# A macaron block on one core: projections in other steps, wide query blocks in another order

## The chip, the cores and the metric

One core of a Trainium2 chip runs the whole program in one launch. The metric is device time in microseconds (us), the median over runs of the same program. Beside it stands one profiled execution, whose trace the rows below come from.

## The reference

`x` is 4 sequences of 1024 tokens of 128 numbers. Three residual stages follow each other: half a gated feed-forward of a layernorm of `x`, an attention stage, and the same half feed-forward again. The attention stage is what the change touches:

```python
h = silu(x @ W1.T + b1) @ W2.T + b2
q, k, v = split(h @ Wg.T + bg, 3)             # 16 heads of 64
dots = einsum('bhid,bhjd->bhij', q, k) * 64 ** -0.5
dots = where(j >= i + 64, -inf, dots)         # a token sees 64 - 1 ahead
out = softmax(dots) @ v
return out @ Wo.T + bo
```

All arithmetic is fp32. The products of q, k and of the scores are made in the kernel from a high and a low part of each operand, three products each.

## The kernel before

The program has three phases: feed-forward, attention, feed-forward. Attention is a loop over 32 **turns**; a turn is one sequence and one pair of heads. The first turn is written out apart, 30 turns run in a loop two by two, and the last is written out apart.

A turn has eight **steps** c = 0 to 7, one for each block of 128 queries. Which block q stands at which step is the list `at_step`. A block q sees (q + 1) x 128 + 64 keys, at most 1024, so `width` runs from 192 (q = 0) to 1024 (q = 7). Narrow blocks (q = 0 to 3) stand at even steps and wide blocks (q = 4 to 7) at odd ones.

What a block goes through, and on which engine:

- `score` on TensorE (L983): the scores of both heads into four PSUM banks, two for each head. For a wide block that follows one of at most 512 keys, the half behind key 512 comes first and doesn't wait for the step before; the rest waits until the exps of the step before are done (`exped`), since they read the same banks.
- `row_max` on VectorE: adds the mask (L737), then makes the two negated row maxima (L742).
- `exps` on ScalarE (L547): exp of both heads with the row sums. Its end lets the next score go on.
- `invert` on VectorE (L747): the reciprocals of the sums. `normalise` on GpSimd (L450, L452) multiplies the rows.
- `turn` on TensorE (L1005), three steps later (`T_LAG`): 128x128 transposes, in groups of four to a bank. The copies out of the bank are `take`: ScalarE's (L555) or VectorE's (L754), by `taker`. At an odd step's block the third group is VectorE's.
- `attend` on TensorE (L1022, L1027): for two steps together, at steps 5, 7, 1 and 3. ScalarE copies the result (`attention_out`, L562), TensorE multiplies it by the output weights (`output`, L963, at steps 6, 0, 2 and 4), VectorE adds that to the residual (`add_output`, L772).

Six **jobs** project h for this or the next turn, each 512 columns into one PSUM bank that all jobs share (`MISC`): v0 and v1 (L904, copied out by VectorE, L761), and k0, k1, q0, q1 (L909). Of a k or q job ScalarE writes the high part (`queries_keys`, L469), then VectorE the low part (`queries_keys_low`, L682). The next job on TensorE waits until VectorE is done with the bank (`misc_read`). `JOBS` says at which step a job stands.

Every engine works through its own list in order. On TensorE a step is: score, the first two groups of transposes, the job, then the third and fourth group with `attend` or `output`. On VectorE it is: `row_max`, the takes, a v copy, `invert`, `add_output`, a k or q low part. On ScalarE it is: takes of the first two groups, `exps`, the other takes and `attention_out`, a k or q high part.

Of the kernel before, what the change touches and what calls it, by code (L numbers as in the profile page):

```python
# [36 lines left out]
def macaron(nc, x, w1t, b1, w2t, b2, wqkvt, bqk, bv, wot, bo, wgatet, wupt, wdownt, out):  # L37
# [13 lines left out]


    STEPS = N // P
    at_step = [0, 7, 2, 6, 1, 5, 3, 4]
    width = [min(q * P + P + WINDOW, N) for q in at_step]

    fulls = [w // P for w in width]
# [11 lines left out]

    OUTPUTS = {6: "o0", 0: "o1", 2: "o2", 4: "o3"}  # L70

    JOBS = {1: "v0", 2: "k0", 3: "v1", 4: "k1", 5: "q0", 6: "q1"}
    FIRST = {"k0": 4, "k1": 5, "q0": 6, "q1": 3}
    JOB_ORDER = list(JOBS.values())

# [11 lines left out]
    with ExitStack() as ctx:  # L87
# [374 lines left out]
        def _(act):  # L462
# [101 lines left out]
            def step(c, i, r, carry=True, more=True):  # L564

                ti, tc = back(i, c, T_LAG)
                turning = carry or c >= T_LAG
                mine = [g for g in range(groups[tc]) if turning and taker(tc, g) == 0]
                for g in mine:
                    if g < 2:  # L570
                        take(tc, g, ti)
                exps(c, i)
                if c in ATTEND_AT and (carry or c >= PV_LAG):
                    for g in mine:
                        if g >= 2:
                            take(tc, g, ti)
                    attention_out(ATTEND_AT[c], i if c >= PV_LAG else i - 1)
                job = JOBS.get(c, "none")
                if job[0] in "kq" and runs(job, carry, more):
                    queries_keys(job, job_turn(job, i), 1 - r if job_turn(job, 0) else r)  # L580
                if c not in ATTEND_AT or not (carry or c >= PV_LAG):
                    for g in mine:
                        if g >= 2:
                            take(tc, g, ti)
# [26 lines left out]
        def _(dve):  # L611
# [175 lines left out]
            def step(c, i, r, carry=True, more=True):  # L787

                ti, tc = back(i, c, T_LAG)
                turning = carry or c >= T_LAG  # L790
                row_max(c, i)
                for g in range(groups[tc]):
                    if turning and taker(tc, g) == 1:
                        take(tc, g, ti)
                job = JOBS.get(c, "none")
                if job[0] == "v":
                    evict(job, i, r, carry, more)
                invert(c, i)
                if c in OUTPUTS:
                    evict(OUTPUTS[c], i, r, carry, more)  # L800
                if job[0] in "kq":
                    evict(job, i, r, carry, more)

            queries_keys_low("q0", 0, 0, FIRST["q0"])
# [28 lines left out]
        def _(pe):  # L833
# [202 lines left out]
            def step(c, i, r, carry=True, more=True):  # L1036
# [2 lines left out]
                turning = carry or c >= T_LAG  # L1039
                attending = c in ATTEND_AT and (carry or c >= PV_LAG)  # L1040

                score(c, i, r)
                if turning:
                    turns_of(tc, ti, (0, 1))
                job = JOBS.get(c, "none")
                if c in JOBS and runs(job, carry, more):
                    k = JOB_ORDER.index(job)
                    earlier = [name for name in JOB_ORDER[:k] if runs(name, carry, more)]
                    name, t = (earlier[-1], i) if earlier else (JOB_ORDER[-1], i - 1)
                    misc_read(name, job_turn(name, t))  # L1050
                    if not carry and k == 0:
                        done(pe, pa.h, "h", CHUNKS - 1)
                    project(job, job_turn(job, i), 1 - r if job_turn(job, 0) else r)
                if turning and attending:
                    turns_of(tc, ti, (2, 3))
                if attending:
# [2 lines left out]
                    output(OUTPUTS[c], job_turn(OUTPUTS[c], i))  # L1059
                if turning and not attending:  # L1060
                    turns_of(tc, ti, (2, 3))

            pe.wait_ge(pa.x1.sem, pa.x1.after("x", CHUNKS - 1))
            for c in range(STEPS):
# [50 lines left out]
```

## Time and profile before

| | us |
|---|---|
| median of 3 runs (1318.96 to 1320.58) | 1320.19 |
| the profiled execution | 1320.85 |
| its span in the trace | 1319.1 |
| TensorE busy in the span | 1265.0 (96%) |
| GpSimd busy | 1152.7 (87%) |
| VectorE busy | 935.2 (71%) |
| ScalarE busy | 848.0 (64%) |

Busy is the time in which an engine executes an instruction by the profile. Some 1.8 us of the profiled execution lie outside the span.

### The profile page before, as it was taken

To read this page: it belongs to the slowest core of one execution; us is meant where nothing else is said; L and a number is where in the kernel's file an instruction comes from. 1 tells how busy PE (TensorE), PEld (TensorE's weight loads), DVE (VectorE), ACT (ScalarE), POOL (GpSimd) and SP (SyncE) were. 2 spreads that over 40 slices of the span, in tenths; PEclk is the share of its full clock that TensorE was granted. 3 is DMA by queue.
4 is the path that set the end of the run, shared out by engine and by line. 5 is a ranking of instruction groups with operands and counts; after the bars stand their busy time and mean duration, and the time that the engine had idled before them with its cause. 6 is when DMAs were issued, how large, how long until landed. Compare 5 with 4: busy or idle time off the path is not lost.

```text
span 1319.1 us, 35417 instructions
## 1 busy us (share of the span) xinstructions
PE 1265.0 (96%) x11374; PEld 1003.0 (76%) x11374; DVE 935.2 (71%) x2126; ACT 848.0 (64%) x1898; POOL 1152.7 (87%) x1086
## 2 busy tenths in 40 slices
PE   6988999999999999999999999999999999999998
PEld 5856777777777777777777777777777777777777
DVE  6856777777677777777677776777776777777755
ACT  3655666666666666666666666666666667666642
POOL 6838999999999999999999999999999999999983
PEclk9997999999999999999999999999999999999999
DMA  4242112111122111111112112111111121120001
GB/s 138 85 152 98 46 46 65 65 46 58 65 65 65 65 65 55 35 65 65 54 51 65 65 65 65 65 63 29 62 65 62 42 65 65 65 65 7 8 17 49
DMA packets 80962, 80.22 MB, mean 61 GB/s; under 512 B 38049, under 2 KB 65314, under 8 KB 80930
## 3 DMA queue, kind: packets, MB, share of 16 engines
q1 hardware_dynamic: 80930, 79.82, 18.6%
q8 instruction: 17, 0.28, 0.1%
q14 instruction: 15, 0.12, 0.0%
HBM read 47.13 MB, written 8.39 MB: 42 GB/s over the span
## 4 chain that ended last, share of the span: by engine, by line
PE 68%; issue 13%; DVE 9%; ACT 5%; POOL 2%; SPq 1%; DMA 1%; DVEq 1%; ACTq 0%; POOLq 0%
PE banks L1005 18%; PE banks L1022 15%; PE banks L983 15%; PE banks L909 5%; DVE negmax L742 5%; PE banks L963 3%; PE banks L874 3%; PE banks L1027 3%; ACT probs L547 3%; DVE banks L737 2%; PE banks L904 2%; ACT qt L469 2%; PE banks L866 1%; PE banks L867 1%; POOL probs L450 1%
## 5 line engine op out<-in xcount | busy, mean ns | idle before, releaser
L450 POOL TENSOR_SCALAR probs<-probs,recips 128x256 f32<-128x256 f32 (+7 forms) x512 | 881.0, 1724 | 106.0 <-DVE recips L747 106.0
L555 ACT ACTIVATE probst<-banks 128x512 f32<-128x512 f32 (+2 forms) x512 | 266.6, 547 | 275.9 <-PE banks L1005 275.9
L547 ACT ACTIVATE probs<-banks,negmax 128x320 f32<-128x320 f32 (+7 forms) x512 | 400.9, 790 | 65.0 <-DVE negmax L742 56.2
L742 DVE TENSOR_REDUCE negmax<-banks 128x1 f32<-128x320 f32 (+7 forms) x512 | 393.9, 811 | 31.8 <-PE banks L983 3.9
L1005 PE MATMUL banks<-ident,probs 128*128 128x128 f32 x2304 | 331.2, 280 | 2.0 <-DVE probst L754 1.3
L983 PE MATMUL banks<-kt,qt 64*128 64x512 f32 (+4 forms) x2496 | 303.3, 369 | 29.2 <-ACT probs L547 29.2
L1005 PEld LDWEIGHTS banks<-ident,probs 128*128 128x128 f32 x2304 | 250.4, 141 | 82.5 <-issue 74.4
L1022 PE MATMUL banks<-probst,vs 128*64 128x128 f32 (+1 forms) x3328 | 278.2, 317 | 0.1
L983 PEld LDWEIGHTS banks<-kt,qt 64*128 64x128 f32 x2496 | 192.3, 186 | 92.5 <-ACT probs L547 49.3
L1022 PEld LDWEIGHTS banks<-probst,vs 128*64 128x64 f32 x3328 | 201.3, 137 | 72.1 <-issue 22.3
L452 POOL TENSOR_SCALAR ends<-probs,recips 128x64 f32<-128x64 f32 x448 | 197.2, 440 | 0.0
L754 DVE COPY probst<-banks 128x512 f32<-128x512 f32 (+2 forms) x224 | 132.6, 592 | 91.0 <-PE banks L1005 91.0
L737 DVE TENSOR_TENSOR banks<-banks,mask 128x128 f32<-128x128 f32 (+2 forms) x480 | 119.4, 292 | 84.1 <-PE banks L983 84.0
L909 PE MATMUL banks<-xth,wsplit 128*128 128x512 f32 x372 | 118.1, 425 | 0.0
L547 ACT ACTIVATION_READ_ACCUMULATOR probs<-banks,negmax 128x1 f32 x512 | 104.3, 204 | 0.0
L747 DVE RECIPROCAL recips<-sums 128x2 f32<-128x2 f32 x256 | 41.5, 162 | 76.7 <-ACT probs L547 72.1
L963 PEld LDWEIGHTS banks<-wo_sb,attn 128*128 128x128 f32 x512 | 74.3, 191 | 9.1 <-ACT attn L562 0.7
L963 PE MATMUL banks<-wo_sb,attn 128*128 (+1 forms) x512 | 78.0, 274 | 0.5 <-ACT attn L562 0.5
L562 ACT ACTIVATE attn<-banks 128x256 f32<-128x256 f32 x128 | 49.2, 384 | 43.1 <-PE banks L1027 41.2
L682 DVE SCALAR_TENSOR_TENSOR qt<-banks,bslot,qt 128x512 fp32r<-128x512 f32 x64 | 47.8, 747 | 40.1 <-ACT qt L469 40.1
L904 PE MATMUL banks<-wslot,hslot 128*128 128x128 f32 x512 | 71.6, 283 | 0.0
L1027 PE MATMUL banks<-probst,vh 128*64 128x128 f32 x896 | 70.7, 273 | 0.0
(72 smaller groups left out, 1041.6 us busy)
## 6 DMA issues: line engine op xcount, KB each, us to landing
xth<-h_split SPq DMA_DIRECT2D x62, 512.0 KB, 4.1
hslot<-h_sb SPq DMA_DIRECT2D x32, 512.0 KB, 3.1
wsplit<-w_split SPq DMA_DIRECT2D x31, 256.0 KB, 4.5
vh<-vs SPq DMA_DIRECT2D x64, 112.0 KB, 2.3
h_split<-qt SPq DMA_DIRECT2D x16, 256.0 KB, 2.2
wslot<-in_wqkvt SPq DMA_DIRECT2D x32, 64.0 KB, 2.5
w_split<-kt SPq DMA_DIRECT2D x4, 512.0 KB, 4.2
y<-xres SPq DMA_DIRECT2D x8, 256.0 KB, 2.3
```

Source lines behind the costliest of these rows:

```text
L450: last = nc.gpsimd.tensor_scalar(here, here, recips[:, c, h:h + 1], None, ALU.mult)
L452: last = nc.gpsimd.tensor_scalar(ends[c][:, half(h)], probs[c][:, h, fulls[c] * P:width[c]], recips[:, c, h:h + 1], None, ALU.mult)
L547: nc.scalar.activation(probs[c][:, h, :], src, ACT.Exp, bias=negmax[:, c, h:h + 1], accum_out=sums[:, c, h:h + 1]).then_inc(exped.sem, 1)
L555: nc.scalar.activation(probst[c // 2 % 2][:, 4 * g:4 * g + w, c % 2 * P:(c % 2 + 1) * P], banks[:, TRANSPOSED[g % 2], 0:w * P].rearrange(" ...
L737: last = nc.vector.tensor_tensor(here, here, hidden, ALU.add)
L742: nc.vector.tensor_reduce(negmax[:, c, h:h + 1], rows[:, h, 0:hi], AX.X, ALU.max, negate=True).then_inc(maxed.sem, 1)
L754: nc.vector.tensor_copy(probst[c // 2 % 2][:, 4 * g:4 * g + w, c % 2 * P:(c % 2 + 1) * P], banks[:, TRANSPOSED[g % 2], 0:w * P].rearrange( ...
L909: last = mm(bank, wsplit[:, "qk".index(kind), sw, :], hsplit[sh][:, j * BANK:(j + 1) * BANK], start=t == 0, stop=t == 2)
L963: last = mm(banks[:, ATTEND, (2 + b) * P:(3 + b) * P], attn[:, j, b * P:(b + 1) * P], w, start=True, stop=True)
L983: last = mm(banks[:, SCORE[h] + b, 0:z - a], qt[r][sq][half(h), at_step[c] * P:(at_step[c] + 1) * P], kt[r][sk][half(h), a:z], start=t == ...
L1005: last = nc.tensor.transpose(banks[:, TRANSPOSED[g % 2], (t - 4 * g) * P:(t - 4 * g + 1) * P], block, ident[:])
L1022: last = mm(banks[half(h), ATTEND, q], vs[r][:, kb, half(h)], probst[p % 2][:, 2 * kb + h, q], start=(kb == 0), stop=False, skip_group_che ...
```

## The change

`at_step` puts the wide blocks in the order 6, 7, 4, 5 (it was 7, 6, 5, 4); the narrow ones stay. Each job but q1 stands at another step: v0 at step 0, k0 at 1, v1 at 2, k1 at 3, q0 at 4, and q1 at 6 as before. On TensorE the jobs q0 and q1 are issued at the end of their step (`AT_END`), behind the last transposes and just ahead of the next score; k0 and k1 now stand in steps with an `attend`. ScalarE makes the high part of k0 and k1 right behind the exps of their step, and that of q0 and q1 at the start of the next step. VectorE makes the low part in the next step: of k0 ahead of `row_max`, of k1, q0 and q1 right behind it.

```diff
--- before.py
+++ after.py
@@ -51,7 +51,7 @@
 
 
     STEPS = N // P
-    at_step = [0, 7, 2, 6, 1, 5, 3, 4]
+    at_step = [0, 6, 2, 7, 1, 4, 3, 5]
     width = [min(q * P + P + WINDOW, N) for q in at_step]
 
     fulls = [w // P for w in width]
@@ -69,7 +69,12 @@
 
     OUTPUTS = {6: "o0", 0: "o1", 2: "o2", 4: "o3"}
 
-    JOBS = {1: "v0", 2: "k0", 3: "v1", 4: "k1", 5: "q0", 6: "q1"}
+    JOBS = {0: "v0", 1: "k0", 2: "v1", 3: "k1", 4: "q0", 6: "q1"}
+
+    AT_END = {4, 6}
+
+    REST_FIRST = ("k0",)
+    REST_LATER = ("k1", "q0", "q1")
     FIRST = {"k0": 4, "k1": 5, "q0": 6, "q1": 3}
     JOB_ORDER = list(JOBS.values())
 
@@ -566,18 +571,27 @@
                 ti, tc = back(i, c, T_LAG)
                 turning = carry or c >= T_LAG
                 mine = [g for g in range(groups[tc]) if turning and taker(tc, g) == 0]
+
+                def high(job):
+
+                    if job[0] in "kq" and runs(job, carry, more):
+                        queries_keys(job, job_turn(job, i), 1 - r if job_turn(job, 0) else r)
+
+                if c - 1 in AT_END:
+                    high(JOBS[c - 1])
                 for g in mine:
                     if g < 2:
                         take(tc, g, ti)
                 exps(c, i)
+                if c % 2:
+                    high(JOBS.get(c, "none"))
                 if c in ATTEND_AT and (carry or c >= PV_LAG):
                     for g in mine:
                         if g >= 2:
                             take(tc, g, ti)
                     attention_out(ATTEND_AT[c], i if c >= PV_LAG else i - 1)
-                job = JOBS.get(c, "none")
-                if job[0] in "kq" and runs(job, carry, more):
-                    queries_keys(job, job_turn(job, i), 1 - r if job_turn(job, 0) else r)
+                if c not in AT_END and c % 2 == 0:
+                    high(JOBS.get(c, "none"))
                 if c not in ATTEND_AT or not (carry or c >= PV_LAG):
                     for g in mine:
                         if g >= 2:
@@ -788,7 +802,12 @@
 
                 ti, tc = back(i, c, T_LAG)
                 turning = carry or c >= T_LAG
+                rest = JOBS.get(c - 1, "none")
+                if rest in REST_FIRST:
+                    evict(rest, i, r, carry, more)
                 row_max(c, i)
+                if rest in REST_LATER:
+                    evict(rest, i, r, carry, more)
                 for g in range(groups[tc]):
                     if turning and taker(tc, g) == 1:
                         take(tc, g, ti)
@@ -798,7 +817,7 @@
                 invert(c, i)
                 if c in OUTPUTS:
                     evict(OUTPUTS[c], i, r, carry, more)
-                if job[0] in "kq":
+                if job[0] in "kq" and job not in REST_FIRST + REST_LATER:
                     evict(job, i, r, carry, more)
 
             queries_keys_low("q0", 0, 0, FIRST["q0"])
@@ -1039,11 +1058,10 @@
                 turning = carry or c >= T_LAG
                 attending = c in ATTEND_AT and (carry or c >= PV_LAG)
 
-                score(c, i, r)
-                if turning:
-                    turns_of(tc, ti, (0, 1))
                 job = JOBS.get(c, "none")
-                if c in JOBS and runs(job, carry, more):
+
+                def run_job():
+
                     k = JOB_ORDER.index(job)
                     earlier = [name for name in JOB_ORDER[:k] if runs(name, carry, more)]
                     name, t = (earlier[-1], i) if earlier else (JOB_ORDER[-1], i - 1)
@@ -1051,6 +1069,13 @@
                     if not carry and k == 0:
                         done(pe, pa.h, "h", CHUNKS - 1)
                     project(job, job_turn(job, i), 1 - r if job_turn(job, 0) else r)
+
+                given = c in JOBS and runs(job, carry, more)
+                score(c, i, r)
+                if turning:
+                    turns_of(tc, ti, (0, 1))
+                if given and c not in AT_END:
+                    run_job()
                 if turning and attending:
                     turns_of(tc, ti, (2, 3))
                 if attending:
@@ -1059,6 +1084,8 @@
                     output(OUTPUTS[c], job_turn(OUTPUTS[c], i))
                 if turning and not attending:
                     turns_of(tc, ti, (2, 3))
+                if given and c in AT_END:
+                    run_job()
 
             pe.wait_ge(pa.x1.sem, pa.x1.after("x", CHUNKS - 1))
             for c in range(STEPS):
```

Three places in the lists of the loop's turn. On VectorE, at the passage from step 0 to step 1, before (the copy of a third group of transposes, the reciprocals of step 0, the output's addition, the mask of step 1):

```order
L754 COPY probst<-banks 128x4x128
L746 ISA
L747 RECIPROCAL recips<-sums 128x2
L769 REGISTER_ALU
L770 ISA
L772 ISA
L772 TENSOR_TENSOR xres<-banks,xres 128x2x128
L732 REGISTER_ALU
L737 TENSOR_TENSOR banks<-banks,mask 128x64 x2
```

and now (L768 is the take, L775 the copy of v0, L761 the reciprocals, L786 the addition, L751 the mask):

```order
L768 COPY probst<-banks 128x3x128
L774 ISA
L775 COPY vs<-banks 128x512
L760 ISA
L761 RECIPROCAL recips<-sums 128x2
L783 REGISTER_ALU
L784 ISA
L786 ISA
L786 TENSOR_TENSOR xres<-banks,xres 128x2x128
L746 REGISTER_ALU
L751 TENSOR_TENSOR banks<-banks,mask 128x128 x2
```

The copy of v0 (`vs`), which stood behind `row_max` and the take of step 1, now stands between step 0's take and its reciprocals; step 1's masks are those of q = 6 (two of 128 columns) and no longer of q = 7 (two of 64).

On VectorE, at the passage from step 2 to step 3, before:

```order
L754 COPY probst<-banks 128x3x128
L746 REGISTER_ALU
L747 RECIPROCAL recips<-sums 128x2
L769 REGISTER_ALU
L770 REGISTER_ALU
L772 ISA
L772 TENSOR_TENSOR xres<-banks,xres 128x2x128
L680 ISA
L682 SCALAR_TENSOR_TENSOR kt<-banks,bslot,kt 128x512
L732 REGISTER_ALU
L737 TENSOR_TENSOR banks<-banks,mask 128x128 x2
```

and now:

```order
L768 COPY probst<-banks 128x4x128
L774 REGISTER_ALU
L775 COPY vs<-banks 128x512
L760 REGISTER_ALU
L761 RECIPROCAL recips<-sums 128x2
L783 REGISTER_ALU
L784 REGISTER_ALU
L786 ISA
L786 TENSOR_TENSOR xres<-banks,xres 128x2x128
L746 REGISTER_ALU
L751 TENSOR_TENSOR banks<-banks,mask 128x64 x2
```

The low part of k0 behind the addition is gone, the copy of v1 has come in behind the take, and the take has four blocks where it had three.

On TensorE, from the first transposes of step 4 to the score of step 5, before (L909 is k1, L963 the output):

```order
L1005 MATMUL banks<-ident,probs 128x128 x8
L953 REGISTER_ALU
L909 MATMUL banks<-xth,wsplit 128x512 x3
L960 REGISTER_ALU
L963 MATMUL banks<-wo_sb,attn 128x128 x2
L1005 MATMUL banks<-ident,probs 128x128 x4
L998 REGISTER_ALU
L1005 MATMUL banks<-ident,probs 128x128 x4
L983 MATMUL banks<-kt,qt 128x320 x6
```

and now (L928 is q0, L982 the output, L1024 a transpose, L1002 the score):

```order
L1024 MATMUL banks<-ident,probs 128x128 x8
L979 REGISTER_ALU
L982 MATMUL banks<-wo_sb,attn 128x128 x2
L1024 MATMUL banks<-ident,probs 128x128 x4
L1017 REGISTER_ALU
L1024 MATMUL banks<-ident,probs 128x128 x2
L1024 MATMUL banks<-ident,ends 128x128
L970 REGISTER_ALU
L928 MATMUL banks<-xth,wsplit 128x512 x3
L1002 MATMUL banks<-kt,qt 128x192 x6
```

The projection has gone from behind the first two groups to the end of the step, and it is q0, whose bank is freed by VectorE's low part of k1 in the same step.

## Rows read from the trace of the kernel before

**Rows 1.** 30 turns, last turn: length; busy PE, PEld, DVE, ACT, POOL; clock; DMA.
```profile
131.80:1217.51 1085.71, 1063.75 (x9994) 844.05 (x9992) 782.23 (x1681) 736.40 (x1680) 993.45 (x900) 1.00 0.18 57
1217.51:1251.76 34.25, 33.09 (x324) 25.96 (x322) 23.90 (x56) 22.04 (x52) 32.36 (x29) 1.00 0.03 8
```

**Rows 2.** The same view: one turn, a row for each of its steps.
```profile
602.29:604.90 2.61, 2.61 (x25) 2.31 (x23) 1.27 (x5) 1.79 (x6) 2.26 (x2) 1.00 0.00 0
604.90:610.84 5.94, 5.94 (x63) 4.77 (x62) 5.17 (x10) 3.76 (x10) 4.56 (x8) 1.00 0.00 0
610.84:614.13 3.29, 3.29 (x26) 2.67 (x25) 1.66 (x4) 2.18 (x6) 3.29 (x2) 1.00 0.00 0
614.13:620.05 5.92, 5.68 (x52) 4.07 (x52) 4.96 (x10) 3.87 (x9) 5.40 (x5) 1.00 0.00 0
620.05:623.74 3.69, 3.69 (x30) 3.19 (x31) 1.86 (x6) 2.58 (x8) 3.34 (x3) 1.00 0.52 173
623.74:629.00 5.26, 5.26 (x59) 4.14 (x58) 4.40 (x10) 3.40 (x7) 5.14 (x6) 1.00 0.13 34
629.00:633.74 4.74, 4.25 (x37) 3.46 (x35) 3.23 (x6) 3.67 (x9) 4.61 (x3) 1.00 0.11 18
633.74:638.42 4.68, 4.68 (x53) 3.50 (x54) 3.63 (x9) 3.27 (x7) 4.51 (x6) 1.00 0.72 262
```

**Rows 3.** TensorE's timeline (start, length, work, [idle before, releaser]): the score of step 7.
```profile
633.74 1.29 PE L983 MATMUL banks<-kt,qt 64*128 64x192 f32 x12 [0.49 <-ACT probs L547]
```

**Rows 4.** VectorE's timeline in that turn, from step 2's take to step 3's maxima.
```profile
614.24 0.56 DVE L754 COPY probst<-banks 128x384 f32<-128x384 f32 x1 [0.68 <-PE banks L1005]
614.71 0.16 DVE L747 RECIPROCAL recips<-sums 128x2 f32<-128x2 f32 x1
614.98 0.42 DVE L772 TENSOR_TENSOR xres<-banks,xres 128x256 f32 x1
615.32 0.74 DVE L682 SCALAR_TENSOR_TENSOR kt<-banks,bslot,kt 128x512 fp32r<-128x512 f32 x1
615.98 0.49 DVE L737 TENSOR_TENSOR banks<-banks,mask 128x128 f32<-128x128 f32 x2
616.59 2.22 DVE L742 TENSOR_REDUCE negmax<-banks 128x1 f32<-128x960 f32 x2
```

**Rows 5.** VectorE's timeline: step 1's masks, maxima and copy of v0, step 4's maxima.
```profile
606.05 0.35 DVE L737 TENSOR_TENSOR banks<-banks,mask 128x64 f32<-128x64 f32 x2
...
606.59 2.36 DVE L742 TENSOR_REDUCE negmax<-banks 128x1 f32<-128x1024 f32 x2 [0.19 <-PE banks L983]
...
609.46 0.68 DVE L761 COPY vs<-banks 128x512 f32<-128x512 f32 x1
...
621.45 0.89 DVE L742 TENSOR_REDUCE negmax<-banks 128x1 f32<-128x320 f32 x2
```

**Rows 6.** ScalarE's timeline: the high part of k0.
```profile
614.53 0.71 ACT L469 ACTIVATE kt<-banks,bslot 128x512 fp32r<-128x512 f32 x1
```

**Rows 7.** TensorE's weight loads in that turn, around v0 and k0, behind k1 and q0.
```profile
607.31 0.97 PEld L904 LDWEIGHTS banks<-wslot,hslot 128*128 128x128 f32 x8
...
608.20 0.14 PEld L1005 LDWEIGHTS banks<-ident,ends 128*128 128x128 f32 x1
...
612.46 0.53 PEld L909 LDWEIGHTS banks<-xth,wsplit 128*128 128x128 f32 x3
...
613.04 0.64 PEld L963 LDWEIGHTS banks<-wo_sb,attn 128*128 128x128 f32 x4
...
623.74 0.97 PEld L983 LDWEIGHTS banks<-kt,qt 64*128 64x128 f32 x12 [0.17 <-issue]
...
626.67 1.94 PEld L1022 LDWEIGHTS banks<-probst,vs 128*64 128x64 f32 x32 [0.36 <-issue]
```

**Rows 8.** TensorE's timeline in the last turn: scores of steps 6 and 7.
```profile
1242.57 1.30 PE L983 MATMUL banks<-kt,qt 64*128 64x64 f32 x12
...
1247.07 1.30 PE L983 MATMUL banks<-kt,qt 64*128 64x192 f32 x12 [0.83 <-ACT probs L547]
```

## The prediction

> **What bounds the kernel now.** I read the busy time by stage first. The 30 turns of the loop last 1085.71 us, 36.19 each, and TensorE is busy for 1063.75 of them, 98% [rows 1]. GpSimd follows with 993.45, 33.1 a turn: a floor, but 3 us below. So nearly all that any order can win is TensorE's idle time, which I looked for next by cutting one turn (36.13 us) at the starts of its eight scores [rows 2]: TensorE is busy all the time but in step 3 (5.68 of 5.92) and step 6 (4.25 of 4.74). The reader is to see that in these two steps alone the next score comes late, and TensorE's timeline says for what: score 7 waits 0.49 us for the exps of step 6 [rows 3], and the one of step 4 in the same way 0.24. Together 0.73 us a turn, 22 us over 30 turns.
>
> Then I followed the waits back. In step 3 ScalarE waits for VectorE's maxima, and VectorE is late since a fixed series stands ahead of its mask [rows 4]: the take (released only when the last transposes of step 2 are done, 0.11 us after score 3 began at 614.13), the reciprocals, the output's addition, the low part of k0, the masks, the maxima, exps, and score 4 at 620.05. From the take's start that is 5.81 us. In step 6 the low part of q0 stands ahead of the mask in the same way. The last turn shows what happens without it, as no k or q is projected there: step 6 lasts from 1242.57 to 1247.07, 4.50 us instead of 4.74 [rows 2, 8]. It still waits, for ScalarE's takes now stand ahead of the exps.
>
> **What the change adds, removes and moves.** The blocks, takes, transposes and attends are the same over a turn, as are the jobs, so TensorE's work changes only at the seams. I go by steps, by what ends last in each. Names: T is the start of a step's score.
>
> *Steps 0 and 2*, 2.61 + 3.29 before [rows 2], were bounded by TensorE, and are so again. v0 comes to step 0 and v1 to step 2, each 0.89 (from L904's first load at 607.31 to the next tile's at 608.20), k0 leaves step 2, 0.58 (612.46 to 613.04) [rows 7]. Step 2 gets the two transposes that step 0 loses. Sum 5.90 + 0.89 + 0.89 - 0.58 = 7.10.
>
> *Step 1.* The lists show that VectorE now does, ahead of step 1's mask, exactly what it did ahead of step 3's: a take of three blocks, reciprocals, the addition, a copy of 512 columns, then the masks and maxima of the same block, q = 6. The v0 copy, 0.68 where it stood before [rows 5], takes the place of the low part, 0.74 [rows 4]: 0.06 less. TensorE issues the three transposes last in step 0, so the take starts 0.11 after T again. Step 1 therefore lasts 0.11 + 5.81 - 0.06 = 5.86, where it had 5.94 and TensorE for its bound. TensorE has less to do there now: k0 for v0 is -0.31, and the score is shorter. From 5.94 less 0.31 the chain ends last by 0.23 or more.
>
> *Step 3* has this chain too: v1's copy in the place of k0's low part, and now the block q = 7. Its maxima take 2.36 instead of 2.22, its masks, of 64 columns instead of 128, 0.35 instead of 0.49 [rows 4, 5]: these two cancel. The take has a block more, but its group ends before the last transpose; I count nothing for that. So 5.86 again, against 5.92 before, with a TensorE that has about as much to do as before.
>
> *Step 4.* k1 leaves it (-0.58, as k0) and a transpose with it (at most 0.14 [rows 7], I take 0.10), so TensorE comes to the end of the step, where q0 now stands, 2.84 after T (3.69 - 0.68, less the 0.17 that the score's first load idles behind a transpose, at 623.74 [rows 7]). q0 needs the shared bank, and VectorE makes the low part of k1 behind the maxima: these end at 621.45 + 0.89, 2.29 after T [rows 5], and 0.74 later, 3.03, the bank is free. So q0 waits about 0.2: this is a wait that was not there. Behind it stand the score of step 5 and all of TensorE. Then the projection itself: 0.58 if the next load may begin as the output's did (613.04), but 0.89 if it must wait as the attend's load did behind q0 (0.53 of loads and 0.36 of idle) [rows 7]. The score's tiles are 64 rows high, the attend's are 64 columns wide, the projection's and the output's are whole; so a change of the tile's shape separates the two cases, and I take 0.89. Step 4: 3.05 + 0.89 = 3.94, between 3.42 (no wait, 0.58) and that.
>
> The Trainium skill (TensorEngine Tiling (Array Packing), Key Properties) says that changing the tiling mode drains TensorE, which speaks against putting q0 and q1 directly ahead of a score. The idle 0.36 behind q0 agrees [rows 7]. By that rule the sum is the one below; without a drain here it would be 9 us less.
>
> *Steps 5 and 7*, 5.26 + 4.68. Their scores and attends only trade places (704 and 832 columns, the attends with q = 7 and q = 6), q0 leaves (-0.89), and the attend begins behind transposes (the same 0.17). Sum 9.22. The low parts of q0 and q1 stand behind the maxima and delay only a take, whose block is wanted a step later.
>
> *Step 6.* No low part ahead of the mask: 4.50 as in the last turn. q1 now fills part of what was idle.
>
> Edits that I cost at nothing: the low part of k0 ahead of step 2's maxima. ScalarE makes the high part behind the exps of step 1 (0.71 [rows 6]) and VectorE the low part, 0.74; so step 2's mask starts up to 0.5 late. Its exps were done when the reciprocals began at 614.71 [rows 4], 3.87 after T, and now at 4.37. What hides it is that score 3 begins at 3.8 with its upper half, which needs no exps of step 2; the score lasts 1.65 (604.90 to the maxima at 606.59 [rows 5]), so its lower half is due at 4.6. If the cover is gone, step 2 gains what is over. v1 waits for the same low part, and comes 1.62 after T (as k0's load at 612.46 [rows 7]), when that is just done. The DMA that loads the next turn's parts is released by q1 at the end of step 6 and wanted by k0 in step 1, a step earlier than before; a whole step 7 and 0 lie between. GpSimd's 33.1 fits as before.
>
> Sum: 7.10 + 5.86 + 5.86 + 3.94 + 9.22 + 4.50 = 36.48, against 36.13: +0.35 a turn, 10.5 us over 30 turns. In the last turn (34.25) the v copies come into the same places: I estimate +1.3, between 0 and 1.7. The first turn, which waits for DMA of the feed-forward's end, I leave at 0, between -1 and 1. The profiled execution had 1320.85, so 1332.65; it lay 0.66 above the median, so 1332.
>
> So the waits that the change removes are real, about 0.24 in step 6 and the low part in step 3, but step 3's place is taken by the v1 copy, step 1 gets the same chain, and TensorE gets a wait and a drain more in step 4.
>
> **Rivals.** *VectorE is not late after all (faster).* If what stands ahead of the mask in steps 1 and 3 is done in time and k1's low part too, TensorE sets these steps: before it was busy 5.94 + 5.68 in steps 1 and 3 [rows 2], less 0.31 for k0 in the place of v0 is 11.31, where I have 11.72; and step 4 loses its 0.2. The turn is 35.87, -0.26, so 1320 - 8 + 1 = 1313. For it: VectorE is busy 72% of the time [rows 1]. It decides from a mask that starts 0.2 earlier than I have it in steps 1 and 3. Against it: the take waits for transposes at the end of the step before, which no list moves. *Nothing changes.* If there is no drain behind q0 (step 4 at 3.63), or if VectorE's pause from the reciprocals' start to the addition's, 0.27 [rows 4], is nearer 0.12 in steps 1 and 3, the turn is 36.48 - 0.3 = 36.18, and with the last turn the time is 1318 to 1323. For it: the lists show register work in that pause, which may run ahead. Against it: the same list stood there before. *More waits.* If step 2's cover fails too, v1 and score 3 wait 0.3: 36.78, so 1341.
>
> **How the numbers follow.** I give the forecast (1324 to 1338) 0.55, no change 0.15, faster 0.21, more waits 0.09. A measurement of this kernel tells about 0.2% (2.6 us) from no change. By the same cases: faster 0.22, within 0.2% 0.13, slower 0.65. The range that leaves out no more than 2 in 10 goes from 1311 to 1343: into the faster case, whose waits can only be removed in part, and past the last one.
>
> **What would show it.** In the changed profile, cut at the scores: steps 0 and 2 together near 7.1; steps 1 and 3 near 5.9 each, with the score behind them waiting for exps and VectorE's take, copy, reciprocals, addition and mask without a pause; a TensorE wait for VectorE's low part ahead of q0 near 0.2 and idle weight loads between q0 and the score; step 6 near 4.5. A step 1 of 5.5 would prove me wrong, and so would a score that starts right behind q0.

## The result and the profile after

The changed kernel takes 1316.70 us, the median of 11 runs (1314.95 to 1318.92). The kernel before had 1318.96 beside it, also over 11 runs (1317.63 to 1321.70). The ratio is 0.998 (0.9972 to 0.9988): a gain of about 0.2%, at the edge of what can be told from no change. The forecast was 1332, slower. The time lies in its range, but the likeliest case and the sign were wrong.

The profiled execution took 1315.37 us, with a span of 1313.5. These are its busy times, which answer to the table of the kernel before: TensorE gained a percent of the span, the shares of the others stand where they were.

```profile
PE 1267.9 (97%) x11374; PEld 992.6 (76%) x11374; DVE 934.8 (71%) x2126; ACT 838.6 (64%) x1898; POOL 1152.1 (88%) x1086
```

The stages of the changed kernel follow, with the columns of [rows 1]: the first turn, the 30 turns of the loop, the last turn, and the first 8 us behind it.

```profile
95.05:130.38 35.33, 28.93 (x229) 21.14 (x228) 24.65 (x52) 21.96 (x50) 28.41 (x26) 0.90 0.25 87
130.38:1209.64 1079.26, 1067.45 (x9993) 834.25 (x9992) 782.12 (x1681) 727.53 (x1680) 993.17 (x900) 1.00 0.18 58
1209.64:1244.70 35.06, 33.02 (x323) 26.16 (x321) 23.34 (x53) 21.87 (x52) 32.87 (x30) 1.00 0.03 8
1244.70:1253.00 8.30, 6.23 (x46) 4.81 (x46) 4.91 (x28) 2.34 (x5) 7.98 (x9) 0.79 0.01 2
```

The loop lasts 1079.26 instead of 1085.71 [rows 1], 35.97 a turn instead of 36.19. The last turn lasts 0.81 longer. Of one turn the eight steps look so (columns as in [rows 2]):

```profile
598.12:601.32 3.20, 3.20 (x32) 2.93 (x30) 1.12 (x4) 2.27 (x7) 3.09 (x3) 1.00 0.06 17
601.32:606.96 5.64, 5.51 (x53) 4.14 (x53) 4.79 (x10) 2.86 (x6) 4.11 (x6) 1.00 0.00 0
606.96:610.66 3.70, 3.70 (x31) 3.23 (x31) 2.46 (x6) 3.18 (x9) 3.35 (x3) 1.00 0.00 0
610.66:616.38 5.72, 5.59 (x51) 3.82 (x50) 4.32 (x9) 3.27 (x9) 5.72 (x6) 1.00 0.00 0
616.38:620.28 3.90, 3.90 (x29) 3.02 (x29) 3.03 (x9) 3.29 (x9) 3.60 (x3) 1.00 0.54 175
620.28:624.75 4.47, 4.47 (x57) 3.58 (x57) 3.76 (x8) 2.94 (x6) 4.47 (x5) 1.00 0.11 31
624.75:629.25 4.50, 4.42 (x37) 3.47 (x36) 2.55 (x5) 2.96 (x8) 4.50 (x5) 1.00 0.00 0
629.25:634.03 4.78, 4.78 (x53) 3.60 (x53) 4.05 (x9) 3.48 (x7) 4.27 (x5) 1.00 0.76 253
```

TensorE still has idle time in steps 1 and 3 (0.13 each) and in step 6 (0.08), so there the next score still comes late, as forecast. But steps 0 to 3 are all shorter than the forecast had them.

### The profile page after: what moved, and what is told of

The parts are those of the page before. It is cut to its first block, busy times and chain, and to the rows that moved or that the text cites. A ratio compares the mean times of both kernels' runs of the same rounds, so it can differ in the third digit from the quotient of the medians.

```text
span 1313.5 us, 35417 instructions
## 1 busy us (share of the span) xinstructions
PE 1267.9 (97%) x11374; PEld 992.6 (76%) x11374; DVE 934.8 (71%) x2126; ACT 838.6 (64%) x1898; POOL 1152.1 (88%) x1086
## 4 chain that ended last, share of the span: by engine, by line
PE 63%; issue 14%; DVE 13%; ACT 6%; DVEq 1%; SPq 1%; DMA 1%; ACTq 0%; POOL 0%; POOLq 0%
PE banks L1024 18%; PE banks L1002 15%; PE banks L1041 11%; DVE negmax L756 6%; ACT probs L552 5%; PE banks L923 4%; PE banks L982 3%; PE banks L893 3%; PE banks L928 2%; DVE banks L751 2%; PE banks L1046 2%; DVE xres L786 2%; DVE vs L775 1%; PE banks L885 1%; PE banks L886 1%
## 5 line engine op out<-in xcount | busy, mean ns | idle before, releaser
L1024 PE MATMUL banks<-ident,probs 128*128 128x128 f32 x2304 | 331.5, 280 | 2.8 <-DVE probst L768 1.7
L1002 PE MATMUL banks<-kt,qt 64*128 64x512 f32 (+4 forms) x2496 | 302.6, 368 | 19.1 <-ACT probs L552 10.6
L1024 PEld LDWEIGHTS banks<-ident,probs 128*128 128x128 f32 x2304 | 248.5, 141 | 84.8 <-issue 67.5
L1002 PEld LDWEIGHTS banks<-kt,qt 64*128 64x128 f32 x2496 | 193.1, 186 | 96.2 <-ACT probs L552 49.2
L751 DVE TENSOR_TENSOR banks<-banks,mask 128x128 f32<-128x128 f32 (+2 forms) x480 | 120.1, 293 | 105.2 <-PE banks L1002 103.7
L768 DVE COPY probst<-banks 128x512 f32<-128x512 f32 (+2 forms) x224 | 132.2, 590 | 75.1 <-PE banks L1024 74.9
L928 PE MATMUL banks<-xth,wsplit 128*128 128x512 f32 x372 | 117.5, 424 | 0.0
L761 DVE RECIPROCAL recips<-sums 128x2 f32<-128x2 f32 x256 | 41.9, 164 | 89.0 <-ACT probs L552 87.0
L982 PE MATMUL banks<-wo_sb,attn 128*128 (+1 forms) x512 | 78.2, 275 | 0.5 <-ACT attn L567 0.5
L928 PEld LDWEIGHTS banks<-xth,wsplit 128*128 128x128 f32 x372 | 60.6, 189 | 12.0 <-DVE kt L696 6.2
L923 PE MATMUL banks<-wslot,hslot 128*128 128x128 f32 x512 | 68.7, 278 | 0.5 <-issue 0.5
L982 PEld LDWEIGHTS banks<-wo_sb,attn 128*128 128x128 f32 x512 | 67.4, 192 | 0.7 <-ACT attn L567 0.7
```

What stands on the lines that cost most here:

```text
L751: last = nc.vector.tensor_tensor(here, here, hidden, ALU.add)
L768: nc.vector.tensor_copy(probst[c // 2 % 2][:, 4 * g:4 * g + w, c % 2 * P:(c % 2 + 1) * P], banks[:, TRANSPOSED[g % 2], 0:w * P].rearrange( ...
L928: last = mm(bank, wsplit[:, "qk".index(kind), sw, :], hsplit[sh][:, j * BANK:(j + 1) * BANK], start=t == 0, stop=t == 2)
L982: last = mm(banks[:, ATTEND, (2 + b) * P:(3 + b) * P], attn[:, j, b * P:(b + 1) * P], w, start=True, stop=True)
L1002: last = mm(banks[:, SCORE[h] + b, 0:z - a], qt[r][sq][half(h), at_step[c] * P:(at_step[c] + 1) * P], kt[r][sk][half(h), a:z], start=t == ...
L1024: last = nc.tensor.transpose(banks[:, TRANSPOSED[g % 2], (t - 4 * g) * P:(t - 4 * g + 1) * P], block, ident[:])
```

## Where a turn's time went

To get rid of the small differences between turns I cut the whole loop at the starts of the scores, for every kernel alike, and took the mean of each step over its turns (us; the experiments are told below):

| kernel | 0 | 1 | 2 | 3 | 4 | 5 | 6 | 7 | turn |
|---|---|---|---|---|---|---|---|---|---|
| before | 2.65 | 5.94 | 3.30 | 5.93 | 3.68 | 5.27 | 4.73 | 4.69 | 36.19 |
| after | 3.20 | 5.69 | 3.72 | 5.72 | 3.89 | 4.47 | 4.50 | 4.78 | 35.97 |
| new jobs, old blocks | 3.42 | 5.78 | 3.50 | 5.64 | 3.89 | 4.58 | 4.50 | 4.68 | 35.99 |
| old jobs, new blocks | 2.40 | 5.81 | 3.52 | 5.78 | 3.58 | 5.16 | 4.72 | 5.04 | 36.01 |
| copy and addition ahead of the take | 3.20 | 5.44 | 3.73 | 5.52 | 3.89 | 4.47 | 4.51 | 4.78 | 35.54 |
| k1's low part first | 3.20 | 5.69 | 3.72 | 5.72 | 3.65 | 4.47 | 4.50 | 4.79 | 35.75 |
| both | 3.20 | 5.44 | 3.73 | 5.52 | 3.65 | 4.47 | 4.51 | 4.79 | 35.30 |
| both, and q0, q1 earlier | 3.20 | 5.44 | 3.72 | 5.52 | 3.57 | 4.47 | 4.51 | 4.79 | 35.21 |

Forecast against measured, by the sum's own terms: steps 0 and 2 7.10 against 6.92, step 1 5.86 against 5.69, step 3 5.86 against 5.72, step 4 3.94 against 3.89, steps 5 and 7 9.22 against 9.25, step 6 4.50 against 4.50. The sum 36.48 against 35.97. So 0.49 of the 0.51 by which it is off lies in steps 0 to 3, and two terms are in question.

**The series on VectorE.** This is VectorE's timeline of the changed kernel, from the take of step 0 to the masks of step 1, and the reciprocals and the addition between steps 2 and 3 (start, length, engine, work, [idle before, releaser]):

```profile
601.43 0.56 DVE L768 COPY probst<-banks 128x384 f32<-128x384 f32 x1 [1.42 <-PE banks L1024]
601.90 0.68 DVE L775 COPY vs<-banks 128x512 f32<-128x512 f32 x1
602.50 0.15 DVE L761 RECIPROCAL recips<-sums 128x2 f32<-128x2 f32 x1
602.57 0.40 DVE L786 TENSOR_TENSOR xres<-banks,xres 128x256 f32 x1
602.89 0.49 DVE L751 TENSOR_TENSOR banks<-banks,mask 128x128 f32<-128x128 f32 x2
...
611.87 0.15 DVE L761 RECIPROCAL recips<-sums 128x2 f32<-128x2 f32 x1
611.94 0.40 DVE L786 TENSOR_TENSOR xres<-banks,xres 128x256 f32 x1
```

The series is as forecast, and the take does start 0.11 after the score (601.43 against 601.32). But the reader should look at the distance from the reciprocals to the addition: 0.07 in both places, where [rows 4] had 0.27. With -0.20 for that pause and -0.02 for the addition, the forecast's 5.86 becomes 5.64, which is this turn's step 1 exactly.

What sets the pause can be read from ScalarE: from how long the block's exps had been done when the reciprocals began. This is ScalarE's timeline, the last exps of step 0 in the changed kernel, then of step 2 in the kernel before:

```profile
600.99 0.22 ACT L552 ACTIVATION_READ_ACCUMULATOR probs<-banks,negmax 128x1 f32 x1
```

```profile
614.43 0.22 ACT L547 ACTIVATION_READ_ACCUMULATOR probs<-banks,negmax 128x1 f32 x1
```

They end at 601.21, 1.29 ahead of the reciprocals at 602.50; and at 614.65, only 0.06 ahead of those at 614.71 [rows 4]. Ten places, one turn of each (exps' end to reciprocals' start, and then reciprocals' start to addition's start):

| place | exps done ahead by | pause |
|---|---|---|
| before, step 2 to 3 | 0.06 | 0.27 |
| before, step 6 to 7 | 0.04 | 0.25 |
| before, step 0 to 1 | 0.12 | 0.20 |
| before, step 4 to 5 | 0.53 | 0.07 |
| after, steps 0 to 1 and 2 to 3 | 1.29, 1.07 | 0.07 |
| after, steps 4 to 5 and 6 to 7 | 0.03 | 0.29, 0.26 |
| old jobs, new blocks, step 2 to 3 | 0.32 | 0.07 |
| v copies on ScalarE, step 0 to 1 | 0.69 | 0.07 |

The kernel before showed the short pause as well, with the same list of instructions on the engine, from step 4 to step 5:

```profile
624.02 0.16 DVE L747 RECIPROCAL recips<-sums 128x2 f32<-128x2 f32 x1
624.09 0.41 DVE L772 TENSOR_TENSOR xres<-banks,xres 128x256 f32 x1
```

The order lists have register work and waits between the two instructions. When the wait of the reciprocals ends late, that work comes behind it and shows as a pause; when the exps were done 0.32 or more ahead, it has run while VectorE was still copying. The timelines leave this work out, but the trace has its times. Here is the last piece of it (count, length in ns, start of the first and of the last), first before, from step 2 to 3, then after, from step 0 to 1; DVEq is VectorE's sequencer, which carries out register work and waits:

```profile
L772 DVEq FUSED_REGOPS  x1: 75/75/75, 614.9 to 614.9; - x1
```

```profile
L786 DVEq FUSED_REGOPS  x1: 75/75/75, 601.8 to 601.8; - x1
```

Before, it comes behind the reciprocals (614.71), and the addition follows it at 614.98. After, it is over some 0.6 ahead of the reciprocals (602.50). Over all turns of the loop in the ten profiles, the pause is 0.07 wherever the exps were done 0.32 or more ahead, and 0.19 to 0.40 wherever they were done 0.17 or less ahead; there the register work begins 0.04 to 0.05 behind the exps' end, in every turn. Two of the kernels below come near to changing that lead alone: they have the same list on VectorE and differ in TensorE's order.

**The output behind v.** The second term is steps 0 and 2. These are TensorE's weight loads, first of the changed kernel, behind v0 and v1, then of the kernel before, behind transposes:

```profile
599.45 0.97 PEld L923 LDWEIGHTS banks<-wslot,hslot 128*128 128x128 f32 x8
600.34 0.53 PEld L982 LDWEIGHTS banks<-wo_sb,attn 128*128 128x128 f32 x4
600.79 0.25 PEld L1024 LDWEIGHTS banks<-ident,probs 128*128 128x128 f32 x2
...
608.58 0.97 PEld L923 LDWEIGHTS banks<-wslot,hslot 128*128 128x128 f32 x8
609.47 0.53 PEld L982 LDWEIGHTS banks<-wo_sb,attn 128*128 128x128 f32 x4
609.91 0.47 PEld L1024 LDWEIGHTS banks<-ident,probs 128*128 128x128 f32 x4
```

```profile
603.62 0.53 PEld L963 LDWEIGHTS banks<-wo_sb,attn 128*128 128x128 f32 x4
604.21 0.42 PEld L1005 LDWEIGHTS banks<-ident,probs 128*128 128x128 f32 x4
...
613.04 0.64 PEld L963 LDWEIGHTS banks<-wo_sb,attn 128*128 128x128 f32 x4
613.60 0.25 PEld L1005 LDWEIGHTS banks<-ident,probs 128*128 128x128 f32 x2
```

v costs its 0.89 as forecast (599.45 to 600.34). But the output behind it takes 0.45 and 0.44 from its first load to the next tile's, where it took 0.59 behind transposes and 0.56 behind k0. That is 0.26 for the two steps, and the sum had counted each tile at what it cost behind its old neighbour. Why the same four loads cost less behind v, no run here shows. The rest, +0.08, is that one turn's steps (5.90) stood for a mean of 5.95, and rounding.

**What was right.** The wait of step 4 and the idle weight loads behind q0 are there, at the forecast size; these are the weight loads of q0 and of the score behind it:

```profile
619.38 0.53 PEld L928 LDWEIGHTS banks<-xth,wsplit 128*128 128x128 f32 x3 [0.21 <-DVE kt L696]
620.28 0.86 PEld L1002 LDWEIGHTS banks<-kt,qt 64*128 64x128 f32 x12 [0.36 <-issue]
```

q0 waits 0.21 for the low part of k1 (forecast 0.2), and the score comes 0.90 behind q0's first load, 0.36 of it idle (forecast 0.89).

## The experiments

The theory to be tested: the fixed series on VectorE behind the take still sets steps 1 and 3, and q0's wait is paid in full; only sizes were off. The rival: VectorE is not late, TensorE or another engine sets these steps, and moving VectorE's copies wins nothing. The first four kernels ran beside 23 runs of the kernel before (1318.82 us), the others beside 9 (1318.86).

**The copy and the addition ahead of the take.** In steps 0 and 2 VectorE copies v and adds the output before the take of the third group:

```diff
-                for g in range(groups[tc]):
-                    if turning and taker(tc, g) == 1:
-                        take(tc, g, ti)
                 job = JOBS.get(c, "none")
                 if job[0] == "v":
                     evict(job, i, r, carry, more)
+                    evict(OUTPUTS[c], i, r, carry, more)
+                for g in range(groups[tc]):
+                    if turning and taker(tc, g) == 1:
+                        take(tc, g, ti)
                 invert(c, i)
-                if c in OUTPUTS:
+                if c in OUTPUTS and job[0] != "v":
                     evict(OUTPUTS[c], i, r, carry, more)
```

> In steps 0 and 2 VectorE does the copy of v and the output's addition ahead of the take, in the time in which it waits for the transposes; nothing else moves. Theory 1 (in steps 1 and 3 the series take, copy, reciprocals, addition, mask ends last): the masks of steps 1 and 3 come some 0.9 us earlier, TensorE sets both steps, 5.4 and 5.5 us instead of 5.64 and 5.72, so -0.45 a turn and about -14 us against the changed kernel: 1302 to 1305. Rival (these steps are set by ScalarE's or TensorE's own work, the idle time behind their exps being only moved): within 3 us of the changed kernel, 1314 to 1319.

Measured: 1302.71 us, ratio 0.9872 (0.9857 to 0.9887). VectorE's timeline at the same place as above, and the window of that step 1:

```profile
598.78 0.69 DVE L775 COPY vs<-banks 128x512 f32<-128x512 f32 x1 [0.65 <-PE banks L924]
599.39 0.41 DVE L786 TENSOR_TENSOR xres<-banks,xres 128x256 f32 x1
599.72 0.55 DVE L768 COPY probst<-banks 128x384 f32<-128x384 f32 x1
600.19 0.15 DVE L761 RECIPROCAL recips<-sums 128x2 f32<-128x2 f32 x1
600.37 0.50 DVE L751 TENSOR_TENSOR banks<-banks,mask 128x128 f32<-128x128 f32 x2
601.06 2.22 DVE L756 TENSOR_REDUCE negmax<-banks 128x1 f32<-128x960 f32 x2 [0.19 <-PE banks L1003]
```

```profile
599.45:604.89 5.44, 5.44 (x53) 4.15 (x52) 4.38 (x10) 3.23 (x6) 4.14 (x7) 1.00 0.00 0
```

From take to mask there are 0.65 now, where there were 1.46 (601.43 to 602.89). The maxima wait for TensorE, and TensorE is busy in all of step 1. Steps 1 and 3 lose 0.25 and 0.20. So the series did set them, and VectorE's lateness ended with it.

**The v copies on ScalarE.** The same seen from another side: VectorE keeps its order, but the copies of v go to ScalarE, behind the exps of their step (the diff leaves out the new function `values`, which makes the copy).

```diff
                 exps(c, i)
+                if JOBS.get(c, "none")[0] == "v":
+                    values(JOBS[c], i, r)
                 if c % 2:
                     high(JOBS.get(c, "none"))
...
-                if job[0] == "v":
-                    evict(job, i, r, carry, more)
                 invert(c, i)
```

> The changed kernel with the copies of v on ScalarE, behind the exps of steps 0 and 2, where it is idle for about 2 us. Theory 1: VectorE's series ahead of the masks of steps 1 and 3 is 0.6 us shorter, TensorE sets both steps, as with the reordered list: 1301 to 1306. Rival (the place of the copy in VectorE's list was not what counted, or ScalarE's later takes become late): 1312 or more.

Measured: 1303.93 us, 0.9885 (0.9861 to 0.9909), and a turn of 35.55, as with the other order (35.54). So it is enough to take the copy out of the series, with the addition still in it.

**k1's low part ahead of the masks.** Step 4's low part of k1 goes ahead of `row_max`, so that the shared bank is free sooner:

```diff
-    REST_FIRST = ("k0",)
-    REST_LATER = ("k1", "q0", "q1")
+    REST_FIRST = ("k0", "k1")
+    REST_LATER = ("q0", "q1")
```

> The low part of k1 goes ahead of the maxima of step 4, as that of k0 does in step 2. Theory 1 (the 0.21 us that q0 waits for the shared bank is paid in full): step 4 goes from 3.90 to about 3.7, -6 us over the loop, 1309 to 1312, since the exps of step 4, later by some 0.2, are only wanted by the lower half of score 5. Rival (the later mask of step 4 makes score 5 or the takes late and gives the wait back): 1315 to 1325.

Measured: 1309.31 us, 0.9927 (0.9915 to 0.9940). TensorE's weight loads from step 4's output to the next score:

```profile
616.85 0.53 PEld L982 LDWEIGHTS banks<-wo_sb,attn 128*128 128x128 f32 x4
617.43 0.64 PEld L1024 LDWEIGHTS banks<-ident,probs 128*128 128x128 f32 x6
...
618.14 0.53 PEld L928 LDWEIGHTS banks<-xth,wsplit 128*128 128x128 f32 x3
619.04 0.86 PEld L1002 LDWEIGHTS banks<-kt,qt 64*128 64x128 f32 x12 [0.36 <-issue]
```

q0's idle 0.21 is gone, the 0.36 behind it stays, and step 4 is 0.24 shorter. The wait was on the path and paid in full.

**The two parts of the change, each alone.** One kernel has the new jobs with the old order of blocks (the first line put back in the kernel after), the other the old jobs with the new order (the second line in the kernel before):

```diff
-    at_step = [0, 6, 2, 7, 1, 4, 3, 5]
+    at_step = [0, 7, 2, 6, 1, 5, 3, 4]
```

```diff
-    at_step = [0, 7, 2, 6, 1, 5, 3, 4]
+    at_step = [0, 6, 2, 7, 1, 4, 3, 5]
```

> The changed kernel with the wide blocks in the order 7, 6, 5, 4 of before. Theory 1 (the jobs' places make the whole difference, the blocks' order only swaps steps 1 and 3, and 5 and 7): within 2 us of the changed kernel, 1314 to 1319. Rival (the gain comes from the blocks' order): back at the kernel before or slower, 1319 to 1325.

> The kernel before with only the wide blocks' order 6, 7, 4, 5. Theory 1: step 3 now has the block of 1024 keys behind the same series of VectorE, +0.1 to +0.2 a turn, the rest as before: 1319 to 1325. Rival (the blocks' order is what gains): 1313 to 1317.

Measured: 1315.90 (0.9975, 0.9966 to 0.9984) and 1315.59 (0.9974, 0.9965 to 0.9984). Each part alone wins a quarter of a percent, and together they win no more. My theory of the second was wrong: a turn is 0.18 shorter, where it had 0.1 to 0.2 more. It left out that the new order of blocks shortens the pause in step 3 too, since the exps of step 2 are done 0.32 ahead there. It also had the rest as before, but steps 1 and 4 are 0.13 and 0.10 shorter, and 5 and 7 together 0.24 longer. The time is the one of its rival, whose claim, that the blocks' order is what gains, holds no better, as the new jobs alone win as much. These rows are VectorE's, the old jobs with the new blocks:

```profile
612.05 0.16 DVE L747 RECIPROCAL recips<-sums 128x2 f32<-128x2 f32 x1
612.12 0.41 DVE L772 TENSOR_TENSOR xres<-banks,xres 128x256 f32 x1
```

By the table of steps, step 3 becomes shorter by 0.29 with the new jobs, by 0.15 with the new blocks, and by 0.21 with both: the pause can be saved once. Added up, the two parts would win 0.38 a turn instead of 0.22; step 3 falls short of its sum by 0.23 and step 4 by 0.10, and step 7 does better than its sum by 0.25. In step 7 the new blocks alone cost 0.35, and only 0.09 with the new jobs, which take the low part of q1 from ahead of the mask there.

**Both repairs together.** The copy and addition ahead of the take, and k1's low part first (the two diffs above).

> The copy and addition ahead of the take (steps 0 and 2) and the low part of k1 ahead of the maxima (step 4) together. Theory 1 (they shorten different steps): the savings add, 35.30 us a turn, 1294 to 1298. Rival (behind both stands one further bound, TensorE or GpSimd): no better than the first alone, 1301 to 1304.

Measured: 1295.57 us, 0.9819 (0.9799 to 0.9838); a turn of 35.30. In the loop 0.43 and 0.22 of the two alone make 0.67 together: they add, as they lie in different steps.

**q0 and q1 ahead of the last transposes.** On top of both, the jobs at the end of steps 4 and 6 change places with the last transposes, so that no 512-column projection stands right ahead of a score:

```diff
+                if given and c in AT_END:
+                    run_job()
                 if turning and not attending:
                     turns_of(tc, ti, (2, 3))
-                if given and c in AT_END:
-                    run_job()
```

> As the one before, but TensorE issues q0 and q1 ahead of the last transposes of their step, so that whole tiles follow them and no score. Theory (the 0.36 us of idle weight loads between a projection and a score is a cost of the order): step 4 shorter by 0.14 us (0.31 for the projection, less 0.17 that the score idles behind transposes anyway), step 6 as before since its exps end it: 4 us below the one before, 1290 to 1294. Rival (TensorE loses as much at the other seam, or q0 waits for the bank): the same as the one before or slower.

Measured: 1289.91 us (1288.24 to 1293.17), 0.9783 (0.9760 to 0.9806): the fastest version of this study. TensorE's weight loads in step 4:

```profile
606.65 0.53 PEld L983 LDWEIGHTS banks<-wo_sb,attn 128*128 128x128 f32 x4
607.10 0.53 PEld L929 LDWEIGHTS banks<-xth,wsplit 128*128 128x128 f32 x3
607.68 0.81 PEld L1025 LDWEIGHTS banks<-ident,probs 128*128 128x128 f32 x6
...
608.76 0.86 PEld L1003 LDWEIGHTS banks<-kt,qt 64*128 64x128 f32 x12 [0.17 <-issue]
```

The idle time ahead of the score falls from 0.36 to 0.17, as it is behind transposes elsewhere. From first load to first load, against the rows of step 4 with k1's low part first: q0 takes 0.58 instead of 0.90 and the output ahead of it 0.45 instead of 0.58, but the transposes, now last, 1.08 instead of 0.71. So most of what q0 saves comes back with the tiles that take its place, and the step gains 0.09 in the mean, where 0.14 was expected. The Trainium skill (TensorEngine Tiling (Array Packing), Key Properties) has a change of tiling mode drain TensorE. Both idle times agree with it, and they show that the size depends on what stands ahead: 0.36 behind a 512-column projection, 0.17 behind a transpose, ahead of the same score. Of the 5.7 us by which this kernel is faster than the one without this edit, 0.09 in 30 turns explains 2.8; the rest lies outside the loop, and its first turn has the highest clock of all profiles (0.95).

This kernel also tests the pause. VectorE's list is that of the kernel with both repairs; only TensorE's last transposes of step 4, and with them VectorE's take, come later. Here are the reciprocals and the addition in step 4, with both repairs and then here:

```profile
610.07 0.17 DVE L761 RECIPROCAL recips<-sums 128x2 f32<-128x2 f32 x1
610.36 0.42 DVE L786 TENSOR_TENSOR xres<-banks,xres 128x256 f32 x1
```

```profile
609.15 0.15 DVE L761 RECIPROCAL recips<-sums 128x2 f32<-128x2 f32 x1
609.22 0.40 DVE L786 TENSOR_TENSOR xres<-banks,xres 128x256 f32 x1
```

The exps of step 4 end 0.03 ahead of the reciprocals in the first and 0.52 ahead in the second, and the pause falls from 0.29 to 0.07. So what shortens it is the lead, and not the list.

**The kernel before once more**, for a second profile of it.

> The kernel before once more, for a second profile. If the profiled execution of before was a slow one, a turn is near 36.08 us here; if its turns are always like that, 36.19 again, and the timed runs' smaller difference lies outside the loop.

Measured: 1319.49 us with turns of 36.17, beside 36.19 in the first profile. The turns of this kernel repeat within 0.02, and the steps of the changed kernel stand again, but for step 4, in the one with k1's low part first. So the 0.22 between before and after is no accident of one profile.

## What stays open between the profile and the timed runs

The two profiles differ by 5.5 us, the medians by 2.3. By stages the loop wins 6.45 and the last turn costs 0.81. Of the rest, the first turn shows 1.64 won (35.33 against 36.97) and what follows the last turn 1.46 lost. At both places TensorE's granted clock differs; a mean between 0.5 and 1 says that it ran at 1.2 GHz for a part of the stretch and at 2.4 GHz for the rest. Here is the first turn in the kernel before, with the same columns:

```profile
94.83:131.80 36.97, 30.89 (x229) 23.01 (x229) 24.74 (x52) 22.23 (x50) 29.11 (x26) 0.82 0.26 87
```

Its clock is 0.82, the kernel after has 0.90, and behind the last turn the kernel after has 0.79 for 8 us, where the kernel before had 1.00. This changes from run to run: the second profile of before has 0.86 over the 36 us from 95. Over whole runs, the 11 of the kernel after have a mean clock of 0.9935, and the 32 runs of before that stood beside the experiments 0.9956. At the same clock of 0.995, 4 runs of before average 1319.41 and 4 of after 1315.14, 4.3 us less; at 0.992 it is 1321.20 (3 runs) against 1317.65 (5), 3.6 less. So at a like clock the change is worth some 4 us, and 1.3 to 2 of them went with a lower clock in these runs; in the loop the clock is 1.00 in both profiles, so by these it fell elsewhere. The loop and the last turn by themselves win 5.6, and the 1.46 lost behind the last turn would make up most of the difference to 4. Whether the change lowers that clock, or chance did, isn't settled. Over the 15 us around the last turn's end four of the seven kernels with the new blocks show 0.89 in their profile and three 1.00; the three profiles with the old blocks show 1.00.

## Why the prediction was wrong, by its own steps

- *What bounds the kernel* (TensorE, with the next score late in steps 3 and 6): right. Step 6 came to 4.50 as forecast.
- *Steps 1 and 3*: the mechanism was right, as the kernel with the copy ahead of the take shows, and the size was wrong. The step that failed is "exactly what it did ahead of step 3's": the same list, but the forecast took over the pause of 0.27 with it, and it measured 0.07. That is 0.2 in each of the two steps. In step 3 further sizes partly cancel: the take comes 0.11 earlier, and with one block more takes 0.14 longer. There the sum also left out the exps of the wider block: its masks and maxima, which were to cancel, save 0.06 up to the first exp, and its exps add 0.11. The rival "nothing changes" named this pause, and the argument against it, "the same list stood there before", was the error: the list is the same, but the exps end more than a microsecond before. The prediction did read, for the edits at nothing, that step 2's exps "were done when the reciprocals began at 614.71"; they had been done for 0.06, and that small lead is what made the pause.
- *Steps 0 and 2*: forecast 7.10, measured 6.92. The output behind a v projection was mis-sized: 0.45 and 0.44 instead of 0.59 and 0.56.
- *Step 4*: the wait of 0.2 and the 0.36 behind q0 were forecast and measured, 0.21 and 0.36. The rule that the prediction named from the Trainium skill (TensorEngine Tiling (Array Packing), Key Properties), that a change of tiling mode drains TensorE, spoke for the right end of this step's bounds.
- *Steps 5, 6 and 7* and the edits at nothing: right within 0.03. Step 2's mask came 0.29 later behind its score (1.23 for 0.94), and the score of step 3 was covered; step 2 had no idle TensorE (3.70 of 3.70). Its exps ended 3.84 after T and not 4.37, so that cover was hardly needed.
- *The last turn*: forecast +1.3, measured +0.8, and the two mis-sized terms (0.66 together) can account for that. *The first turn* was left at 0; its 1.64 goes with a clock of 0.90 instead of 0.82.
- *The sum*: +0.35 a turn was forecast, -0.22 measured. The two terms are 0.4 (pause) and 0.26 (output); without them the sum would have been -0.31, near the measured one and with its sign. That the time still lies in the range owes to the range, which reached down into the rivals, and not to the sum.
- *The rivals*: "nothing changes" comes nearest to the timed runs (1318 to 1323 against 1316.70) and named the right cause, a shorter pause in steps 1 and 3, though with 0.15 less for each where 0.20 was measured, and without the output's loads. "VectorE is not late after all" comes nearest by the turn (35.87 against 35.97), but not by the mechanism: VectorE was late, and when it no longer was, steps 1 and 3 lasted 10.96 together, not 11.31. That its turn comes so near is luck.

## What to carry to other kernels

A pause between two instructions of an engine is not part of their list: before it goes into a sum, look for the same pair elsewhere in the trace, and see how long the wait ahead of it had been over. An instruction's time by its neighbour is worth a look too, as the same tile cost 0.59 behind one neighbour and 0.45 behind another. And when two forecast edits save the same wait, it is saved once: try each alone.

## What the runs showed of the hardware that was not expected

- The pause from the reciprocals to the addition on VectorE is 0.07 when the awaited exps were done 0.32 or more before, and 0.19 to 0.40 when they were done 0.17 or less before. In the second case the register work that stands behind the reciprocals begins only 0.04 to 0.05 after the exps' end; in the first it is over by the time they start.
- The output's four loads cost 0.44 to 0.45 behind v's eight matmuls of 128 columns, 0.58 to 0.59 between transposes, and 0.45 behind transposes when a 512-column projection follows (the fastest kernel, 606.65 to 607.10).
- In the loop, which runs turns two by two, step 1 alternates between 5.64 and 5.74 in the kernel after, as the take starts 0.11 or 0.21 behind the score. In the later case VectorE's sequencer carries out a register instruction of 0.05 (L766) between the end of the wait for the transposes and the take, in each first turn of the two; in the other it does not stand there. With the copy ahead of the take the step lasts 5.44 in both turns, though the take still alternates.
- The granted clock in the first turn is between 0.76 and 0.95 in the ten profiles over the 36 us from 95, and is not the same in two profiles of one kernel (0.81 and 0.86).
